# A graph and attention layer on one core: maxima over partitions by TensorE, tiles normalized two ahead, and the key bias inside the key product

## The chip, the cores and the metric

The kernel runs on one core of a Trainium2 chip. Its time is the device time of one launch in microseconds (us). A core has TensorE (PE, with its weight loads as PEld), VectorE (DVE), ScalarE (ACT), GpSimd (POOL) and SyncE (SP, which issues most transfers). They run side by side and meet only at semaphores, and each runs its own instructions in order. Smaller is better.

## The reference, cut to what matters

The change lies in what is computed first: the normalized rows, the key features and the moments of keys with rows.

```python
xn = _layernorm(x, axis=-1)                      # 6250 nodes x 256, no gain or bias
x = x + gnn(xn, edges (src, dst sorted), ...) + mix(xn, ...)
x = x + ffn(_layernorm(x), ...)                  # mixture of experts
# inside mix: attention with linear features, 8 heads of 32
k = xn @ Wk + bk
phi(k) = where(k > 0, k + 1, exp(k))
kv = einsum('blhd,blhe->bhde', phi(k), v)        # v = xn @ Wv + bv
k_sum = phi(k).sum(axis=1)
# inside gnn
agg = segment_sum(xn[src], dst, num_segments=6250)   # 106250 edges, sorted by dst
```

The kernel does not form v for every node: it sums phi(k)ᵀ·[xn, 1] over all nodes (the moments) and applies Wv to that sum afterwards. For the edges it needs, for each of 208 groups of 512 edges, the lowest destination node, because each group is summed into a window of 40 nodes of the accumulator that begins there. The lowest of a group is a minimum over the 128 partitions, made as a maximum of negated numbers. It also needs one flag, whether any edge lies outside its window.

## The kernel before, in words

The program is a row of blocks with a barrier between them: front, mixer, rest of the edges, graph layer, routing, experts. Only the front (`front_phase`, L201 to L557) is touched. It goes over 49 tiles of 128 rows, in 7 groups of 7 tiles. For a tile t:

- SyncE loads x a group at a time into one of two buffers (`load`, L287). Load b+2 is issued when the last tile of group b has been normalized, so the buffer is free.
- VectorE takes the statistics of each tile (`stats`, L383), and once per group turns them into scales (`scales`, L389: seven aggregations, then twelve dependent small steps for 1/sqrt). `normalize` (L397) writes the normalized tile to `xnb`.
- ScalarE rounds it to fp16 (`high`, L484), and GpSimd makes the fp16 remainder (L349): the two are the table that the edges gather from.
- TensorE transposes the tile into psT (L538). ScalarE saves it twice (L502 and L503), and GpSimd makes its low part `xs_stage` (L355). The transposed tile is double buffered, and ScalarE writes tile t only when GpSimd has made the low part of tile t-2.
- TensorE multiplies it with wk into psK (`keys`, L541), VectorE adds the key bias, which lies in all 128 partitions, into `kb` (`keys`, L407 to L412), ScalarE makes exp and relu of `kb` (L509, L510), VectorE combines them into `kphi` (L418), and TensorE adds kphiᵀ·[xn, 1] into psM (`moments`, L550).

Each engine has its order written out by hand, as a loop over steps s. In step s VectorE does `normalize(s)`, the statistics of the next group (from its fourth tile on), a piece of work on the edges (`prepare_edges`), `keys(s-2)` and `feature_map(s-3)`. TensorE does `transposes(s)`, `keys(s-1)` and `moments(s-4)`. A wait in one of these rows holds everything behind it on that engine.

The two maxima over partitions are done by GpSimd, by the collective `partition_all_reduce` (L359 after the table part of tile 2 and the low part of tile 1; L377 at turn 32), which leaves the result in all partitions. GpSimd also clears the accumulator in two halves (L361 at turn 8, L366 at turn 16) and makes the low parts of the mixer's weights (L369, L374, turns 22, 24 and 27).

SyncE stores the normalized rows and the table per group, and the transposed tiles per four. Its loop is in order: the store of four transposed tiles waits for GpSimd's low part of the last of them, and the load of x stands behind it in the queue when its group ends later.

Of the kernel before, what the change touches and what calls it, by code (L numbers as in the profile page):

```python
# [37 lines left out]
AX = mybir.AxisListType  # L38
RMAX = bass.bass_isa.ReduceOp.max

P = 128
# [159 lines left out]
def front_phase(nc, io, sb, psum, sem, edges, accT, ident, src_t, dst_rel, base_i, flag_i, iota_w, wq, w1, colb,  # L201
# [6 lines left out]
    CHUNKS = -(-TILES // C)  # L208

    LAST_CUTS = (TILES - 4, TILES - 2)  # L210
    assert B % 2
# [6 lines left out]
    with ExitStack() as ctx:  # L218
        wk = sb(ctx, "wk", [P, K2, D])
        bk = sb(ctx, "bk", [P, D])  # L220
        xin = sb(ctx, "xin", [P, 2, T, D])
# [4 lines left out]
        xsb = sb(ctx, "xs_stage", [P, 2, 2, K2, C * P], F32R)  # L226
        kb = sb(ctx, "kb", [P, 2, D])
        ek = sb(ctx, "ek", [P, 2, D])
# [17 lines left out]
        anyout = sb(ctx, "anyout", [P, 1])  # L246
        anyall = sb(ctx, "anyall", [P, 1])
        psT = psum(ctx, "psT", [P, 2, 512])
# [16 lines left out]
        made = sem(ctx, "made")  # L265
        to_reduce = sem(ctx, "to_reduce")
        reduced = sem(ctx, "reduced")
        nstep = sem(ctx, "nstep")
# [6 lines left out]
        k_ready = sem(ctx, "k_ready")  # L275
        kb_ready = sem(ctx, "kb_ready")
        ek_ready = sem(ctx, "ek_ready")
# [59 lines left out]
        def _(pool):  # L337
# [3 lines left out]
                               base=0, pattern=[[-1, P]], channel_multiplier=1).then_inc(made, 1)  # L341
            pool.memset(xnb[:, :, :, D:D + 1], 1.0).then_inc(made, 1)
            pool.iota(iota_w[:], [[1, W]], base=0, channel_multiplier=0, allow_small_or_imprecise_dtypes=True)
            for t in range(TILES + 1):
# [6 lines left out]
                if t:  # L351
# [4 lines left out]
                                       ALU.subtract).then_inc(lowT_ready, 1)  # L356
                if t == 2:
                    pool.wait_ge(to_reduce, 1)
                    pool.partition_all_reduce(nbase[:], low[:], P, RMAX).then_inc(reduced, 1)  # L359
                elif t == 8:  # L360
                    pool.memset(accT[:, 0, :], 0.0)  # L361
                elif t == 13:
                    pool.wait_ge(xs_out[0], 16)
                    pool.dma_start(xs[:], io["xs_dram"][:, :, :, 0:GN].bitcast(F32R)).then_inc(xs_in, 16)
                elif t == 16:
                    pool.memset(accT[:, 1, :], 0.0)  # L366
                elif t == 22:
                    pool.wait_ge(raw_high, 1)
                    pool.tensor_tensor(wq[:, 1, :, :].rearrange("p k d -> p (k d)"), wq_raw,  # L369
                                       wq[:, 0, :, :].rearrange("p k d -> p (k d)").bitcast(F32), ALU.subtract)  # L370
                elif t in (24, 27):
                    k = (t - 24) // 3
                    pool.wait_ge(raw_high, 2)
                    pool.tensor_tensor(w1[:, 1, k, :], w1_raw[:, k * FF:(k + 1) * FF], w1[:, 0, k, :].bitcast(F32), ALU.subtract)  # L374
                elif t == 32:
                    pool.wait_ge(to_reduce, 2)
                    pool.partition_all_reduce(anyall[:], anyout[:], P, RMAX).then_inc(reduced, 1)  # L377

        @block.vector
        def _(dve):  # L380
# [40 lines left out]
            def lowest_nodes():  # L421
# [3 lines left out]
                step(nc.vector.tensor_reduce(low[:], dst_f[:].rearrange("p (s c) -> p s c", c=CPS), AX.X, ALU.min))  # L425
                nc.vector.tensor_scalar(low[:], low[:], -1.0, None, ALU.mult).then_inc(to_reduce, 1)

            def prepare_edges(s):

                if s == 10:  # L430
                    dve.wait_ge(reduced, 1)
                    dve.wait_ge(edges_in, 16)
                    step(nc.vector.scalar_tensor_tensor(out=nbase[:], in0=closed[:], scalar=-1.0, in1=nbase[:],
                                                        op0=ALU.mult, op1=ALU.min))
# [14 lines left out]
                elif s == 19:  # L449
                    nc.vector.tensor_reduce(anyout[:], outside[:], AX.X, ALU.max).then_inc(to_reduce, 1)  # L450
                elif s == 20:
                    step(nc.vector.scalar_tensor_tensor(out=dst_rest[:], in0=dst_f[:], scalar=BIG, in1=outside[:],
                                                        op0=ALU.add, op1=ALU.mult))
                elif s == 24:
                    nc.vector.tensor_scalar(dst_rest[:], dst_rest[:], -BIG, None, ALU.add).then_inc(rest_ready, 1)
                elif s == 40:
                    dve.wait_ge(reduced, 2)
                    step(nc.vector.tensor_copy(flag_i[:], anyall[:]))

            for t in range(T):  # L460
                stats(t)
            dve.wait_ge(w_in[1], 16)
            for s in range(TILES + 3):
                if s < TILES:
                    if s % T == 0:
                        scales(s // T)
                    normalize(s)
                for j in ((), (), (), (0, 1), (2, 3), (4, 5), (6,))[s % T]:
                    t = (s // T + 1) * T + j
                    if t < TILES:  # L470
                        stats(t)
# [12 lines left out]
        def _(act):  # L484
# [20 lines left out]
            def exponentials(t):  # L505
                act.wait_ge(kb_ready, t + 1)
                if t >= 2:
                    act.wait_ge(kphi_ready, t - 1)
                nc.scalar.activation(ek[:, t % 2, :], kb[:, t % 2, :], ACT.Exp)  # L509
                nc.scalar.activation(rk[:, t % 2, :], kb[:, t % 2, :], ACT.Relu).then_inc(ek_ready, 1)  # L510

# [19 lines left out]
        def _(pe):  # L531
# [26 lines left out]

            pe.wait_ge(made, 2)
# [1500 lines left out]
```

## Time and profile before

| | |
|---|---|
| time, median of 3 runs | 1810.94 us (1806.64 to 1811.08) |
| the profiled execution | 1808.89 us, span 1806.8 us |
| PE, PEld busy | 1575.1 us (87%), 1307.9 us (72%) |
| DVE busy | 1157.5 us (64%) |
| ACT busy | 717.1 us (40%) |
| POOL busy | 1107.9 us (61%) |
| mean granted clock of TensorE | 0.944 of full |
| the front's last work on TensorE | ends at 176.5 us |
| the mixer's first work on TensorE | starts at 179.3 us |

```profile
## 2 busy tenths in 40 slices
PE   3677688999899988099999999999999966999996
PEld 2556577777777777078888888888888855888885
DVE  5976688887788885324444455444454444999998
...
POOL 3655777777777777257777676677664003566663
PEclk8889799999999998589999999999999987999998
```

A digit is the busy share of a fortieth of the span (45.2 us) in tenths, and for PEclk the clock that TensorE was granted, in tenths of full speed. The front is the first four digits. In the trace's timeline a row gives the start, the duration, the engine, the line, the operation with its output and inputs, and in brackets how long the engine sat idle before it and what ended that.

### The profile page before, as it was taken

The numbers are of one execution on the slowest core, as the hardware profiler recorded it, in microseconds if no ns is written. First come the engines' busy times: TensorE is split into PE (matmuls) and PEld (weight loads), VectorE is DVE, ScalarE is ACT, GpSimd is POOL, SyncE is SP. The second block draws the span as 40 slices with busy tenths as digits, with TensorE's granted clock in tenths as the row PEclk, the third lists the DMA queues.
The fourth block names the chain that finished last, engine by engine and source line by source line (L and its number), as shares of the span: only waits on it lengthen the run. The fifth ranks groups of instructions, "written<-read, shape, count | busy, mean of one in ns | idle before, by whom it ended". The sixth has DMA issues, their size and how long they took to land. (4 is left out here: it accounts for less than half of the span.)

```text
span 1806.8 us, 30388 instructions
## 1 busy us (share of the span) xinstructions
PE 1575.1 (87%) x10606; PEld 1307.9 (72%) x10606; DVE 1157.5 (64%) x2830; ACT 717.1 (40%) x1343; POOL 1107.9 (61%) x1088
## 2 busy tenths in 40 slices
PE   3677688999899988099999999999999966999996
PEld 2556577777777777078888888888888855888885
DVE  5976688887788885324444455444454444999998
ACT  3545454545555553222232222322223324444442
POOL 3655777777777777257777676677664003566663
PEclk8889799999999998589999999999999987999998
DMA  5575545544444443534445444454443112111111
GB/s 188 186 246 203 172 137 148 165 139 145 140 136 137 141 131 111 189 104 135 139 141 158 138 137 145 123 158 143 133 147 101 35 32 79 32 45 46 46 46 47
DMA packets 129810, 226.91 MB, mean 126 GB/s; under 512 B 16041, under 2 KB 93839, under 8 KB 129423
## 3 DMA queue, kind: packets, MB, share of 16 engines
q0 software_dynamic: 53664, 134.71, 25.9%
q1 hardware_dynamic: 76015, 90.49, 15.2%
q8 instruction: 77, 1.26, 0.3%
q14 instruction: 54, 0.44, 0.1%
HBM read 179.82 MB, written 45.32 MB: 125 GB/s over the span
## 5 line engine op out<-in xcount | busy, mean ns | idle before, releaser
L588 POOL DMA_INDIRECT ring<-table_dram,src_t x832 | 827.1, 994 | 318.3 <-issue 238.9
L1617 PE MATMUL psF<-h_split,w_ih 128*128 128x500 f32 (+1 forms) x1872 | 434.0, 386 | 2.0 <-DVE h_split L1493 2.0
L1617 PEld LDWEIGHTS psF<-h_split,w_ih 128*128 128x128 f32 x1872 | 337.3, 189 | 63.2 <-DVE h_split L1493 2.5
L1861 POOL TENSOR_TENSOR hg_split<-hg,hg_split 128x500 fp32r<-128x500 f32 (+1 forms) x104 | 146.0, 1414 | 117.6 <-ACT hg_split L1889 117.5
L614 PEld LDWEIGHTS psG<-oh,ring 128*128 128x128 f16 x3328 | 100.0, 97 | 144.8 <-issue 137.2
L614 PE MATMUL psG<-oh,ring 128*128 128x40 f16 x3328 | 119.1, 181 | 95.6 <-issue 46.9
L1137 PE MATMUL psF<-x_split,w 128*128 128x500 f32 (+1 forms) x624 | 176.0, 429 | 0.0
L1974 PE MATMUL psF<-z_split,e 128*128 128x500 f32 (+1 forms) x624 | 149.0, 385 | 16.4 <-DVE z_split L1904 16.4
L1152 PE MATMUL psN<-w,ff_split 128*125 128x256 f32 x1200 | 156.1, 286 | 4.3 <-DVE ff_split L1017 2.6
L1152 PEld LDWEIGHTS psN<-w,ff_split 128*125 128x125 f32 x1200 | 146.5, 187 | 7.0 <-DVE ff_split L1017 3.8
L1985 PE MATMUL psN<-e,hg_split 128*125 128x512 f32 x400 | 144.0, 397 | 1.3
L1137 PEld LDWEIGHTS psF<-x_split,w 128*128 128x128 f32 x624 | 121.4, 208 | 30.4 <-issue 11.0
L1974 PEld LDWEIGHTS psF<-z_split,e 128*128 128x128 f32 x624 | 111.9, 191 | 37.6 <-issue 16.5
L629 DVE TENSOR_TENSOR accT<-accT,psG 128x80 f32 x208 | 48.6, 234 | 115.3 <-PE psG L614 63.7
L1987 PE MATMUL psN<-e,hg_split 128*125 128x256 f32 x400 | 111.9, 280 | 0.0
L1437 ACT ACTIVATE gi<-psF,gnn_cols 128x500 f32<-128x500 f32 (+1 forms) x52 | 34.5, 663 | 185.9 <-PE psF L1617 185.9
L856 ACT ACTIVATE ff_hidden<-psF,colb 128x500 f32<-128x500 f32 (+1 forms) x104 | 68.8, 662 | 96.1 <-DVE ff_split L1017 60.7
L1541 DVE TENSOR_TENSOR gi<-gi,gg 128x500 f32<-128x500 f32 (+1 forms) x52 | 34.2, 658 | 101.8 <-ACT gg L1437 101.8
L1888 ACT ACTIVATE hg<-psF,e1b 128x500 f32<-128x500 f32 (+1 forms) x104 | 69.0, 664 | 73.4 <-PE psF L1974 61.6
L1549 DVE TENSOR_TENSOR hl<-go,gi 128x500 f32<-128x500 f32 (+1 forms) x52 | 33.2, 659 | 98.8 <-ACT gi L1451 98.8
L1630 PE MATMUL psN<-w_fc,hl 128*125 128x256 f32 x400 | 92.1, 384 | 1.7 <-DVE hl L1549 1.7
L1985 PEld LDWEIGHTS psN<-e,hg_split 128*125 128x125 f32 x400 | 74.1, 185 | 23.5 <-DVE ym L1927 4.3
(196 smaller groups left out, 2756.7 us busy)
## 6 DMA issues: line engine op xcount, KB each, us to landing
ring<-table_dram,src_t POOLq DMA_INDIRECT x832
xs_dram<-xs_stage SPq DMA_DIRECT2D x12, 1024.0 KB, 5.1
xs<-xs_dram POOLq DMA_DIRECT2D x12, 1000.0 KB, 6.0
g_xs<-xs_dram POOLq DMA_DIRECT2D x12, 1000.0 KB, 10.3
xin<-in_x SPq DMA_DIRECT2D x7, 896.0 KB, 7.5
xng<-xn_dram SPq DMA_DIRECT2D x12, 500.0 KB
s_dram<-rows_sum SPq DMA_DIRECT2D x12, 500.0 KB
s1g<-s_dram SPq DMA_DIRECT2D x12, 500.0 KB
```

The costliest lines, as they stand in the source:

```text
L588: pool.indirect_dma_start(out=self.ring[:, t % RING, c, :], out_offset=None, in_=self.table[:, :], in_offset=bass.IndirectOffsetOnAxis(ap= ...
L614: last = self.nc.tensor.matmul(psG[:, t % 2, k * W:(k + 1) * W], self.ring[:, t % RING, c, cut:cut + P], self.oh[:, t % OH, c, :], start=( ...
L856: nc.scalar.activation(fh[:, s % 2, 0:n], psF[:, pos % F, 0:n], ACT.Relu, bias=colb[:, B1 + s:B1 + s + 1])
L1137: last = nc.tensor.matmul(psF[:, pos % F, 0:n], w1[:, wp, k, s * P:(s + 1) * P], x1_s[:, xp, k, 0:n], start=(k == 0 and (wp, xp) == PARTS[0]),
L1152: last = nc.tensor.matmul(psN[0:SUB, p, s % 2, :], ff_s[:, fp, k, s * SUB:(s + 1) * SUB], w2[:, wp, k, :], start=(k == 0 and (fp, wp) == P ...
L1617: last = nc.tensor.matmul(psF[:, pos % F, 0:n], w_ih[:, wp, k, x * DH + m * P:x * DH + (m + 1) * P], h_s[:, xp, k, 0:n], start=(k == 0 and ...
L1630: last = nc.tensor.matmul(psN[0:SUB, s % 2, j, :], hl[:, k, cut:cut + SUB], w_fc[:, k, :], start=(k == 0), stop=(k == HM - 1))
L1861: pool.tensor_tensor(h_s[:, 1, m, 0:n], hx[:, m % 2, 0:n], h_s[:, 0, m, 0:n].bitcast(F32), ALU.subtract).then_inc(h_low, 1)
L1888: nc.scalar.activation(hx[:, m % 2, 0:n], psF[:, m % F, 0:n], ACT.Gelu, bias=bias)
L1974: last = nc.tensor.matmul(psF[:, m % F, 0:n], e1[:, wp, m // HM, k, (m % HM) * P:(m % HM + 1) * P], z_s[:, half, xp, k, 0:n], start=(k == ...
L1985: nc.tensor.matmul(psN[0:SUB, j, :], h_s[:, 0, m, j * SUB:(j + 1) * SUB], e2[:, m, :, :].rearrange("p t d -> p (t d)"), start=(m == 0), st ...
L1987: last = nc.tensor.matmul(psN[0:SUB, j, 0:D], h_s[:, 1, m, j * SUB:(j + 1) * SUB], e2[:, m, 0, :], start=False, stop=(m == TILES - 1))
```

## The change

There are three parts, all in the front.

First, the maxima. For the groups' lowest nodes TensorE transposes the [128, 208] array in two pieces of 104 columns into a new PSUM tile psE, VectorE takes the maximum along the free axis ([104, 2]), multiplies an identity with it (`diag`), and TensorE multiplies a matrix of ones with that, which puts each maximum in all 128 partitions. The flag is one transpose and one maximum, and is kept in partition 0 alone. Both collectives are gone from GpSimd.

Second, VectorE normalizes two tiles ahead: in step s it does `normalize(s+2)`, with the statistics and scales that belong to it moved along; the steps run from -2.

Third, the key bias. It is split into a rounded and a remaining part in two partitions (`split_bias`, five small VectorE instructions at the start), and TensorE adds it as the first product of each key accumulation, with a stationary [2, 128] of ones. VectorE's addition and `kb` are gone; ScalarE reads psK directly, and TensorE may write psK again only when ScalarE has read it (`ek_ready`), not when VectorE has.

```diff
-            sp.dma_start(bk[:], io["mix_bkv"][:, 0:D]).then_inc(w_in[1], 16)
+            sp.dma_start(bk[:, 0, :], io["mix_bkv"][0:2, 0:D]).then_inc(w_in[1], 16)   # now ahead of load(0)
...
+            pool.memset(ones[:], 1.0).then_inc(made, 1)
...
-                if t == 2:
-                    pool.wait_ge(to_reduce, 1)
-                    pool.partition_all_reduce(nbase[:], low[:], P, RMAX).then_inc(reduced, 1)
-                elif t == 32:
-                    pool.wait_ge(to_reduce, 2)
-                    pool.partition_all_reduce(anyall[:], anyout[:], P, RMAX).then_inc(reduced, 1)
...
-            def keys(t):
-                dve.wait_ge(k_ready, t + 1)
-                if t >= 2:
-                    dve.wait_ge(ek_ready, t - 1)
-                nc.vector.tensor_tensor(kb[:, t % 2, :], psK[:, t % 2, 0:D], bk[:], ALU.add).then_inc(kb_ready, 1)
+            def split_bias():
+                dve.wait_ge(w_in[1], 16)
+                dve.wait_ge(made, 1)
+                step(nc.vector.tensor_copy(bk_high[:], bk[:, 0, :]))
+                step.start(nc.vector.tensor_tensor(bk[:, 0, :], bk[:, 0, :], bk_high[:].bitcast(F32), ALU.subtract))
+                step.start(nc.vector.tensor_scalar(bk[:, 1, :], bk_high[:].bitcast(F32), ident[0:2, 0:1], None, ALU.mult))
+                step.wait()
+                nc.vector.scalar_tensor_tensor(out=bk_s[:], ...).then_inc(bias_ready, 1)
+                nc.vector.tensor_scalar(ones_s[:], ident[0:2, :], 0.0, 1.0, ALU.mult, ALU.add).then_inc(bias_ready, 1)
...
+                if s == 6:
+                    dve.wait_ge(low_t, 1)
+                    step(nc.vector.tensor_reduce(lowest[:], psE[0:HALF, 0, 0:2 * P]..., AX.X, ALU.max))
+                elif s == 7:
+                    for c in range(2):
+                        nc.vector.tensor_scalar(diag[:, c, :], ident[0:HALF, 0:HALF], lowest[:, c:c + 1], None, ALU.mult
+                                                ).then_inc(diag_ready, 1)
+                elif s == 10:
+                    dve.wait_ge(nbase_ps, 1)
...
-            for s in range(TILES + 3):
-                if s < TILES:
-                    if s % T == 0:
-                        scales(s // T)
-                    normalize(s)
+            split_bias()
+            for s in range(-AHEAD, TILES + 3):
+                n = s + AHEAD
+                if n < TILES:
+                    if n % T == 0:
+                        scales(n // T)
+                    normalize(n)
...
-                if 2 <= s < TILES + 2:
-                    keys(s - 2)
...
             def exponentials(t):
-                act.wait_ge(kb_ready, t + 1)
+                act.wait_ge(k_ready, t + 1)
...
             def keys(t):
                 pe.wait_ge(xT_saved, t + 1)
                 if t >= 2:
-                    pe.wait_ge(kb_ready, t - 1)
+                    pe.wait_ge(ek_ready, t - 1)
+                nc.tensor.matmul(psK[:, t % 2, 0:D], ones_s[:], bk_s[:], start=True, stop=False)
                 for k in range(K2):
                     last = nc.tensor.matmul(psK[:, t % 2, 0:D], xTf[:, t % 2, k, :], wk[:, k, :],
-                                            start=(k == 0), stop=(k == K2 - 1))
+                                            start=False, stop=(k == K2 - 1))
...
+                if s == 4:
+                    pe.wait_ge(low_ready_all, 1)
+                    for c in range(2):
+                        last = nc.tensor.transpose(psE[0:HALF, 0, c * P:(c + 1) * P], low[:, c * HALF:(c + 1) * HALF], ident[:])
+                    last.then_inc(low_t, 1)
+                elif s == 9:
+                    pe.wait_ge(diag_ready, 2)
+                    for c in range(2):
+                        last = nc.tensor.matmul(psE[:, 1, c * HALF:(c + 1) * HALF], ones[:], diag[:, c, :], start=True, stop=True)
+                    last.then_inc(nbase_ps, 1)
+                elif s == 30:
+                    pe.wait_ge(any_ready, 1)
+                    nc.tensor.transpose(psE[0:1, 0, 0:P], anyout[:], ident[:]).then_inc(any_t, 1)
```

How the rows stand on VectorE after the first set of scales, before the change (xnb is a normalized tile, st statistics, kb key plus bias, kphi the key features):

```order
L404 TENSOR_SCALAR xnb<-xin,mv,rstd 128x256 x2
L424 CAST dst_f<-dst_t 128x832
L425 TENSOR_REDUCE low<-dst_f 128x208
L426 TENSOR_SCALAR low<-low 128x208
L404 TENSOR_SCALAR xnb<-xin,mv,rstd 128x256
L412 TENSOR_TENSOR kb<-psK,bk 128x256
L404 TENSOR_SCALAR xnb<-xin,mv,rstd 128x256
L387 BN_STATS st<-xin 128x6 x2
L412 TENSOR_TENSOR kb<-psK,bk 128x256
L418 SCALAR_TENSOR_TENSOR kphi<-ek,rk 128x256
```

and in the changed kernel, at the same place:

```order
L410 TENSOR_SCALAR xnb<-xin,mv,rstd 128x256 x4
L393 BN_STATS st<-xin 128x6 x2
L435 CAST dst_f<-dst_t 128x832
L436 TENSOR_REDUCE low<-dst_f 128x208
L437 TENSOR_SCALAR low<-low 128x208
L410 TENSOR_SCALAR xnb<-xin,mv,rstd 128x256
L393 BN_STATS st<-xin 128x6 x2
L410 TENSOR_SCALAR xnb<-xin,mv,rstd 128x256
L393 BN_STATS st<-xin 128x6 x2
L429 SCALAR_TENSOR_TENSOR kphi<-ek,rk 128x256
L410 TENSOR_SCALAR xnb<-xin,mv,rstd 128x256
L393 BN_STATS st<-xin 128x6
```

Four tiles are normalized ahead of the work on the edges (L435 to L437) where there were two, and no kb row stands between kphi and the next tile.

On TensorE, from the third tile on, before:

```order
L538 MATMUL psT<-ident,xnb 128x128 x2
L546 MATMUL psK<-wk,xT_full 128x256 x2
L538 MATMUL psT<-ident,xnb 128x128 x2
L546 MATMUL psK<-wk,xT_full 128x256 x2
L555 MATMUL psM<-xnb,kphi 128x257 x2
L538 MATMUL psT<-ident,xnb 128x128 x2
L546 MATMUL psK<-wk,xT_full 128x256 x2
L555 MATMUL psM<-xnb,kphi 128x257 x2
```

and after:

```order
L556 MATMUL psT<-ident,xnb 128x128 x2
L563 MATMUL psK<-bk_split,ones_split 128x256
L565 MATMUL psK<-wk,xT_full 128x256 x2
L585 MATMUL psE<-ident,low 104x128 x2
L556 MATMUL psT<-ident,xnb 128x128 x2
L563 MATMUL psK<-bk_split,ones_split 128x256
L565 MATMUL psK<-wk,xT_full 128x256 x2
L574 MATMUL psM<-xnb,kphi 128x257 x2
```

The bias product L563 stands ahead of each key product, and the two transposes into psE (L585) ahead of the fifth tile's.

On GpSimd, around the first collective (two rows of L359, and one L349 ISA row behind them), before:

```order
L355 TENSOR_TENSOR xs_stage<-xT_full,xs_stage 128x2x128
L349 TENSOR_TENSOR xhl<-xnb,xhl 128x256
L355 TENSOR_TENSOR xs_stage<-xT_full,xs_stage 128x2x128
L359 ISA
L359 ISA nbase<-low 128x208
L349 ISA
L349 TENSOR_TENSOR xhl<-xnb,xhl 128x256
L355 TENSOR_TENSOR xs_stage<-xT_full,xs_stage 128x2x128
```

and after:

```order
L367 TENSOR_TENSOR xs_stage<-xT_full,xs_stage 128x2x128
L361 TENSOR_TENSOR xhl<-xnb,xhl 128x256
L367 TENSOR_TENSOR xs_stage<-xT_full,xs_stage 128x2x128
L361 TENSOR_TENSOR xhl<-xnb,xhl 128x256
L367 TENSOR_TENSOR xs_stage<-xT_full,xs_stage 128x2x128
```

The table parts and the low parts follow one another there with nothing between.

## Rows read from the trace of the kernel before

**Rows 1.** Stretches, TensorE: start:end length, busy (records), granted clock, DMA share, GB/s.
```profile
12.24:20.54 8.30, 7.77 (x31) 1.00 0.56 199
20.54:41.14 20.60, 5.91 (x22) 0.67 0.28 83
41.14:88.92 47.78, 32.12 (x141) 0.92 0.59 202
88.92:112.11 23.19, 17.44 (x71) 0.87 0.79 251
112.11:130.01 17.90, 15.88 (x70) 0.91 0.63 212
130.01:158.31 28.30, 16.19 (x70) 0.82 0.52 182
158.31:177.00 18.69, 18.21 (x90) 1.00 0.85 296
```

**Rows 2.** Waits of the first 178 us: total us, times, longest.
```profile
PE psT L538 <- DVE xnb L404: 40.4, 13, 12.2
...
PE psK L546 <- ACT xs_stage L503: 22.3, 3, 12.7
...
POOL xhl L349 <- issue: 15.0, 2, 7.6
...
POOL anyall L377 <- issue: 6.0, 1, 6.0
POOL nbase L359 <- issue: 5.5, 1, 5.5
```

**Rows 3.** TensorE timeline after the first collective: start, us, engine, line, operation, [idle].
```profile
33.60 0.79 PE L546 MATMUL psK<-wk,xT_full 128*128 128x256 f32 x1 [12.69 <-ACT xs_stage L503]
```

**Rows 4.** Timeline of one tile late in the front, TensorE and ScalarE.
```profile
166.17 0.38 PE L538 MATMUL psT<-ident,xnb 128*128 128x128 f32 x2
...
166.39 1.03 PE L546 MATMUL psK<-wk,xT_full 128*128 128x256 f32 x4
...
167.44 0.42 ACT L510 ACTIVATE rk<-kb 128x256 f32<-128x256 f32 x1
...
168.12 0.38 PE L538 MATMUL psT<-ident,xnb 128*128 128x128 f32 x2
```

**Rows 5.** VectorE timeline, a tile with two sets of statistics.
```profile
118.62 0.81 DVE L404 TENSOR_SCALAR xnb<-xin,mv,rstd 128x256 f32<-128x256 f32 x1
...
120.02 0.40 DVE L412 TENSOR_TENSOR kb<-psK,bk 128x256 f32<-128x256 f32 x1
120.34 0.56 DVE L418 SCALAR_TENSOR_TENSOR kphi<-ek,rk 128x256 f32<-128x256 f32 x1
120.83 0.81 DVE L404 TENSOR_SCALAR xnb<-xin,mv,rstd 128x256 f32<-128x256 f32 x1
```

**Rows 6.** VectorE timeline, ends of the scale chain of one group.
```profile
126.53 0.57 DVE L392 BATCH_NORM_AGGREGATE mv<-st 128x2 f32<-128x6 f32 x7
...
129.54 0.41 DVE L404 TENSOR_SCALAR xnb<-xin,mv,rstd 128x256 f32<-128x256 f32 x1
```

**Rows 7.** Groups by form, split fp32 product of the mixer's second layer: busy, mean ns.
```profile
L1152 PE MATMUL psN<-w,ff_split 128*125 128x256 f32 x1200 | 156.1, 286 | 4.3 <-DVE ff_split L1017 2.6 <-DVE ya L951 1.6
```

**Rows 8.** Timeline around the first clearing of the accumulator.
```profile
44.12 6.09 DVE L404 TENSOR_SCALAR xnb<-xin,mv,rstd 128x256 f32<-128x256 f32 x1
...
44.73 5.34 POOL L361 MEMSET accT<- 128x6290 f32 x1
```

**Rows 9.** Groups by form of the front, GpSimd: the weight's low halves.
```profile
L374 POOL TENSOR_TENSOR w<-ring,w 128x1024 fp32r<-128x1024 f32 x2 | 4.8, 2376 | 0.0
```

**Rows 10.** Queue of SyncE: issue of the fourth load of x.
```profile
60.93 0.63 SPq L288 DMA_DIRECT2D xin<-in_x  x1
```

**Rows 11.** DMA issues of 60 to 62 us: KB each, us to landing.
```profile
xin<-in_x SPq DMA_DIRECT2D x1, 896.0 KB, 7.9
```

**Rows 12.** VectorE timeline: the first statistics on that load.
```profile
71.14 0.74 DVE L387 BATCH_NORM_STATS2 st<-xin 128x6 f32<-128x256 f32 x2
```

More of the change, by code:

```diff
@@ L208, in front_phase @@
     CHUNKS = -(-TILES // C)
+    AHEAD = 2
+    HALF = NSG // 2
     LAST_CUTS = (TILES - 4, TILES - 2)
@@ L219, in front_phase @@
         wk = sb(ctx, "wk", [P, K2, D])
-        bk = sb(ctx, "bk", [P, D])
+        bk = sb(ctx, "bk", [2, 2, D])
+        bk_high = sb(ctx, "bk_high", [2, D], F32R)
+        bk_s = sb(ctx, "bk_split", [2, D], F32R)
+        ones_s = sb(ctx, "ones_split", [2, P], F32R)
         xin = sb(ctx, "xin", [P, 2, T, D])
@@ L246, in front_phase @@
         anyout = sb(ctx, "anyout", [P, 1])
-        anyall = sb(ctx, "anyall", [P, 1])
+        anyall = sb(ctx, "anyall", [1, 1])
+        lowest = sb(ctx, "lowest", [NSG // 2, 2])
+        diag = sb(ctx, "diag", [NSG // 2, 2, NSG // 2])
+        ones = sb(ctx, "front_ones", [NSG // 2, P])
+        psE = psum(ctx, "psE", [P, 2, 512])
         psT = psum(ctx, "psT", [P, 2, 512])
@@ L265, in front_phase @@
         made = sem(ctx, "made")
-        to_reduce = sem(ctx, "to_reduce")
-        reduced = sem(ctx, "reduced")
+        low_ready_all = sem(ctx, "lowest_ready")
+        low_t = sem(ctx, "lowest_t")
+        diag_ready = sem(ctx, "diag_ready")
+        nbase_ps = sem(ctx, "nbase_ps")
+        any_ready = sem(ctx, "any_ready")
+        any_t = sem(ctx, "any_t")
         nstep = sem(ctx, "nstep")
@@ L275, in front_phase @@
         k_ready = sem(ctx, "k_ready")
-        kb_ready = sem(ctx, "kb_ready")
+        bias_ready = sem(ctx, "bias_ready")
         ek_ready = sem(ctx, "ek_ready")
@@ L425, in lowest_nodes @@
                 step(nc.vector.tensor_reduce(low[:], dst_f[:].rearrange("p (s c) -> p s c", c=CPS), AX.X, ALU.min))
-                nc.vector.tensor_scalar(low[:], low[:], -1.0, None, ALU.mult).then_inc(to_reduce, 1)
+                nc.vector.tensor_scalar(low[:], low[:], -1.0, None, ALU.mult).then_inc(low_ready_all, 1)
             def prepare_edges(s):
-                if s == 10:
-                    dve.wait_ge(reduced, 1)
+                if s == 6:
+                    dve.wait_ge(low_t, 1)
+                    step(nc.vector.tensor_reduce(lowest[:], psE[0:HALF, 0, 0:2 * P].rearrange("p (c n) -> p c n", c=2), AX.X, ALU.max))
+                elif s == 7:
[4 more added lines that the diff above has]
+                    dve.wait_ge(nbase_ps, 1)
                     dve.wait_ge(edges_in, 16)
-                    step(nc.vector.scalar_tensor_tensor(out=nbase[:], in0=closed[:], scalar=-1.0, in1=nbase[:],
+                    step(nc.vector.scalar_tensor_tensor(out=nbase[:], in0=closed[:], scalar=-1.0, in1=psE[:, 1, 0:NSG],
                                                         op0=ALU.mult, op1=ALU.min))
@@ L449, in prepare_edges @@
                 elif s == 19:
[L450 removed]
+                    nc.vector.tensor_reduce(anyout[:], outside[:], AX.X, ALU.max).then_inc(any_ready, 1)
                 elif s == 20:
@@ L455, in prepare_edges @@
                     nc.vector.tensor_scalar(dst_rest[:], dst_rest[:], -BIG, None, ALU.add).then_inc(rest_ready, 1)
-                elif s == 40:
-                    dve.wait_ge(reduced, 2)
-                    step(nc.vector.tensor_copy(flag_i[:], anyall[:]))
+                elif s == 34:
+                    dve.wait_ge(any_t, 1)
+                    step(nc.vector.tensor_reduce(anyall[:], psE[0:1, 0, 0:P], AX.X, ALU.max))
+                    step(nc.vector.tensor_copy(flag_i[0:1, :], anyall[:]))
+            split_bias()
             for t in range(T):
                 stats(t)
-            dve.wait_ge(w_in[1], 16)
-            for s in range(TILES + 3):
-                if s < TILES:
-                    if s % T == 0:
-                        scales(s // T)
-                    normalize(s)
[L468 to L471, printed above, removed]
+            for s in range(-AHEAD, TILES + 3):
[4 more added lines that the diff above has]
+                    normalize(n)
+                    for j in ((), (), (), (0, 1), (2, 3), (4, 5), (6,))[n % T]:
+                        t = (n // T + 1) * T + j
+                        if t < TILES:
+                            stats(t)
                 if s == 1:
@@ L557, in moments @@
                 last.then_inc(acc_done, 1)
-            pe.wait_ge(made, 2)
+            pe.wait_ge(made, 3)
+            pe.wait_ge(bias_ready, 2)
             pe.wait_ge(w_in[0], 16)
             for s in range(TILES + 4):
+                if s == 4:
[11 more added lines that the diff above has]
+                    nc.tensor.transpose(psE[0:1, 0, 0:P], anyout[:], ident[:]).then_inc(any_t, 1)
                 if s < TILES:
```

10 lines of the change are left out of this document (5 added, 5 removed).

## The prediction

> **What bounds the kernel now.** I first read the share of busy time by slices: TensorE is the busiest engine from the fifth slice on, but in the first four, the front, no engine is near full. The reader is to see there that the front is a stage of waits. A barrier ends it, so what it loses is lost whole, and nothing behind it depends on how it ran. So I stay with the first 177 us. The stretches of [rows 1] begin and end at a tile's transposes: those of tiles 0, 5, 7, 21, 28, 35 and 42, the last one holding tiles 42 to 48 and the drain. TensorE is busy for 113.5 us of 164.8. The worst is 20.54 to 41.14, two tiles in 20.6 us.
>
> The list of waits says for whom: 40.4 us of TensorE's idle time is ahead of the transposes, for VectorE's normalized tile, and 22.3 us ahead of the key product [rows 2]. GpSimd itself sat 15.0 us in two waits with nothing to wait for, behind the two collectives, and 6.0 and 5.5 us ahead of them [rows 2]. The key product of tile 4 stood 12.69 us idle, until 33.60 [rows 3]: ScalarE could not save a transposed tile, since GpSimd had not made the low part of the tile two before.
>
> Where nothing of that kind disturbs, TensorE is full: from one pair of transposes to the next 1.95 us (166.17 to 168.12), at the higher clock level [rows 4]. In tiles with two sets of statistics and GpSimd at work it is VectorE that sets the pace, 2.21 us from one normalize to the next, 0.40 of it for the bias [rows 5]. Between groups comes the scale chain, 3.0 us from the aggregations (126.53) to the first normalize (129.54), in which VectorE gives TensorE nothing [rows 6].
>
> **The bias product, the one thing that costs.** It is one product of 256 columns per tile, 49 in all, in the single-pass type. The trace of before has no such product with two rows of contraction. From below: the split products of the same 256 columns take 156.1 us for 1200, 0.130 us each [rows 7]. From above: one record of the key product, 1.03 / 4 = 0.26 us [rows 4]. It is of the first kind in type and columns, so I take 0.13, and a tile on TensorE becomes 2.08 us. For 49 tiles the two ends are 6.4 and 12.6 us. The two transposes and two small products for the maxima and the one for the flag are five fp32 pieces, at about 0.2 us each by the pair of transposes in [rows 4]: 1.0 us in all, within the rounding of the stretches below.
>
> **The bias leaves VectorE.** 0.33 us per tile from start to start (120.02 to 120.34) [rows 5] makes 2.21 into 1.88 us, below TensorE's 2.08. So in these tiles TensorE is next to limit, and the gain there is only 0.13 us a tile.
>
> psK is now free when ScalarE's relu is done instead of VectorE's sum. In [rows 4] the relu of a tile starts at 167.44 and takes 0.42, ending at 167.86; the next key product would start at 168.12 + 0.22 = 168.34. That leaves 0.5 us, so I cost this wait at nothing. Queued behind it are the moments, and for them wait VectorE's next feature map and normalize.
>
> **Two tiles ahead.** When the scale chain runs, TensorE has two tiles in hand. The feature map stands behind the chain on VectorE, though, as the rows of the order show (L429 after the scales). It is needed for the moments about two tiles, 4.2 us, after the step begins, and comes after 3.0 + 0.6 + 0.4 us: hidden by a hair in an even stretch, and in the first group, which has little work in flight yet, late by some 1.2 us (my estimate from the same durations). The cover would be gone if the step began late, and then the lateness would be exposed one for one.
>
> **The sum, by stretches of [rows 1].**
> - Start: the small load of the bias is now issued ahead of the first x. An issue took 0.63 us [rows 10]; +0.6. The five small operations lie in the wait for x. The stretch 12.24 to 20.54 stays as it is, since the work on the edges holds it; 0.
> - 20.54 to 41.14: two tiles at 2.08 and the 1.2 us of the first scales are 5.4 instead of 20.6: -15.2.
> - 41.14 to 88.92, fourteen tiles: 14 x 2.08 = 29.1. GpSimd's clearing of the accumulator takes 5.34 us, and VectorE's normalize beside it lasts 6.09 instead of 0.4 [rows 8]. GpSimd's low parts and the feature map are both blocked, with 1 to 1.5 us of slack, so I take 4 us for each of the two clearings. Another 2.4 us I give to the lower clock behind them and to the added work on the edges. 39.5 instead of 47.8: -8.3.
> - 88.92 to 112.11, seven tiles: 14.6, plus GpSimd's two weight pieces of 2.38 us [rows 9], which hold VectorE and the low parts, at 2 us each: 18.5 instead of 23.2: -4.7.
> - 112.11 to 130.01: 14.6 and 0.4 for unevenness, 15 instead of 17.9: -2.9.
> - 130.01 to 158.31 has the second collective; again 15 instead of 28.3: -13.3.
> - 158.31 to 177: seven bias products, 0.9; +1 with rounding.
> - The loads of x come later than they are wanted. The fourth load was issued at 60.93 [rows 10], landed 7.9 us later [rows 11], and its first statistics ran at 71.14 [rows 12]: a lead of 10.2 us. Its place in SyncE's queue stays behind the store of four transposed tiles, which waits for GpSimd and so for TensorE's tiles. But the statistics move two tiles up (4.2 us), and the scale chain (3.0) no longer lies between. That leaves 3.0 us against 7.9, short by 4.9. About 3 us of it is covered, as TensorE has normalized tiles and finished feature maps in hand. The next load is placed alike, the others better. +3 in all.
>
> Together -39.8 us. The span becomes 1767.0, and the profiled execution's 1808.89 becomes 1769.1; the median of the runs before is 2 us above that execution, so 1770.
>
> [...]
>
> **Rivals.**
>
> A, the loads bound the front. The shortfalls of 4.9 us are exposed in full for two loads, and a third (the seventh) is short by 2, so 12 instead of 3. And since the front then moves the same bytes in three quarters of the time, at a DMA share already of 0.79 to 0.85 in two stretches [rows 1], each landing is longer by perhaps 2 us, three times: 6 more. 1770 + 15 = 1785. For it speaks the in-order queue; against it that two stretches run at 0.63 and 0.59 or less, with room.
>
> B, better cover. Everything behind the fifth tile runs at TensorE's pace except for the two clearings. 44 tiles x 2.08 = 91.5, plus 8, plus 1.2 for the first group, plus a drain of 4.5, from 21.1: the front ends at 126 instead of 177. 1809 - 51 = 1758. Against it: VectorE needs some 14 us per group of 14.6 (four tiles with statistics at up to 1.88, three without at about 1.2, and 3.0 for the chain), which leaves no room for the work on the edges or for weights.
>
> C, the waits on GpSimd are only half the collectives'. Those behind them, 15.0 us [rows 2], would remain if GpSimd must fetch something for its next operation in any case. 1770 + 14 = 1784. For it: the row names no releaser. Against it: the same operations ran without such a wait before the first collective. [...]
>
> D, slower. The key product waits for ScalarE in every tile. If the bank comes free late, transposes, moments and VectorE's feature map all wait in a ring, and the price is 49 times the wait. From 39.8 / 49 = 0.8 us of wait per tile on the change loses. With 1.2 us per tile, three more pieces of ScalarE like its relu of 0.42, it would be +59 - 40, so 1829. For it: ScalarE has four other pieces ahead of that relu in each tile. Against it stand the 0.5 us of slack of [rows 4].
>
> **How the numbers follow.** The forecast, 1770, gets 0.66, with a range of its own of 1764 to 1777. A 0.16, B 0.10, C 0.04, D 0.02, and 0.02 for what I have not seen. The unknown cost of the bias product is at most 6.2 us more, and the clearings could cost their full 5.34 each [rows 8]. The range reaches towards B and A without taking in their ends: 1761 to 1784. What a measurement of this kernel can tell from no change is about 0.3%, 5.4 us. Faster by more than that are all of the forecast, A, B and C, and most of the rest: 0.97. Within it 0.01, slower 0.02.
>
> **What the profile after would show.** GpSimd has no idle time without a releaser in the front, and TensorE's key product no wait of 12 us: else C. The bias product's group has 49 records; the step from one tile's transposes to the next in an even stretch is 2.05 to 2.1 us, not 2.2. TensorE's wait ahead of the transposes for xnb falls from 40 us to under 10, most of it at the clearings. VectorE waits for x inside the front, in two or three places, by 3 to 6 us: more, or TensorE idle as long, is A. TensorE's key product waiting for ScalarE's relu in most tiles would be D. The last moments end near 138 us. I am wrong if the front ends after 150 or before 128, or if the mixer takes longer than before.

## The result, and the profile after

The changed kernel takes 1786.04 us (median of 4 runs, 1783.22 to 1788.73) against 1808.79 before: ratio 0.9876, 95% interval 0.9853 to 0.9899. It is faster by 23 us, 1.2%. Forecast were 40 us and 1770, in a range up to 1784. The direction held; the size did not. Its profiled execution took 1783.22 us with a span of 1781.1, 25.7 us less than the span before.

The same stretches as in [rows 1], from tile 0's transposes to those of tiles 5, 7, 21, 28, 35 and 42 and to the end of the last moments at 155 (start:end length, busy with records, granted clock, DMA share, GB/s):

```profile
12.40:24.27 11.87, 11.56 (x37) 1.00 0.41 145
24.27:29.17 4.90, 4.90 (x23) 1.00 1.00 288
29.17:73.45 44.28, 38.41 (x159) 0.92 0.70 231
73.45:96.14 22.69, 18.62 (x78) 0.93 0.87 290
96.14:115.32 19.18, 19.18 (x79) 0.91 0.45 145
115.32:132.76 17.44, 17.44 (x78) 1.00 0.75 273
132.76:155.00 22.24, 22.19 (x99) 1.00 0.78 270
```

| stretch, tiles | before | forecast | after |
|---|---|---|---|
| 0 to 5 | 8.3 | 8.3 | 11.9 |
| 5 to 7, first collective | 20.6 | 5.4 | 4.9 |
| 7 to 21, two clearings | 47.8 | 39.5 | 44.3 |
| 21 to 28, weights | 23.2 | 18.5 | 22.7 |
| 28 to 35 | 17.9 | 15 | 19.2 |
| 35 to 42, second collective | 28.3 | 15 | 17.4 |
| 42 to the last moments | 18.7 | 19.7 | 22.2 |

The reader is to see two things. Where the collectives stood, the forecast holds to 0.5 us once and to 2.4 the other time. Everywhere else each stretch is 2.5 to 5 us longer than forecast, where the sum had set 3 us aside for late loads of x, over all of them. And TensorE's busy time equals the length of a stretch from tile 28 on: it no longer waits, and yet seven tiles take 17.4 us, 2.5 each instead of 2.08.

The waits of the first 156 us (total us, times, longest) against [rows 2]:

```profile
PE psT L556 <- DVE xnb L410: 12.4, 1, 12.4
...
ACT ek L527 <- DVE kphi L429: 9.2, 4, 4.2
...
PE psM L574 <- DVE kphi L429: 7.3, 4, 3.5
DVE st L393 <- DMA xin<-in_x: 6.1, 3, 2.8
...
PE psK L563 <- ACT rk L528: 2.6, 1, 2.6
```

GpSimd's waits without a releaser are gone. The 40.4 us of TensorE's waits for normalized tiles are 12.4, all of it the start. What is new is the wait for the feature map. The stage behind the barrier is as it was: from the mixer's first product to the end 1627.4 us before (179.35 to 1806.8) and 1625.4 after (155.72 to 1781.1).

One tile late in the front, which answers to [rows 4]:

```profile
107.69 0.38 PE L556 MATMUL psT<-ident,xnb 128*128 128x128 f32 x2
...
108.00 0.18 PEld L563 LDWEIGHTS psK<-bk_split,ones_split 2*128 2x128 f32 x1 [0.17 <-issue]
108.00 0.38 PE L563 MATMUL psK<-bk_split,ones_split 2*128 2x256 f32 x1
108.31 0.73 PEld L565 LDWEIGHTS psK<-wk,xT_full 128*128 128x128 f32 x4
108.31 1.13 PE L565 MATMUL psK<-wk,xT_full 128*128 128x256 f32 x4
...
109.28 1.03 PE L574 MATMUL psM<-xnb,kphi 128*128 128x257 f32 x4
...
110.15 0.38 PE L556 MATMUL psT<-ident,xnb 128*128 128x128 f32 x2
```

The moments of the tile of [rows 4], before:

```profile
167.25 1.03 PE L555 MATMUL psM<-xnb,kphi 128*128 128x257 f32 x4
```

From transposes to transposes it is 2.46 us instead of 1.95. The bias product begins 0.31 after the transposes, where the key product began 0.22 after them; the key product 0.31 after the bias product; the moments 0.97 after the key product, where it was 0.86. So it costs 0.09 + 0.31 + 0.11 = 0.51 us, and not the 0.13 that one product of 256 columns takes among its like.

The other place is the chain, here in the group at 89 us:

```profile
89.87 2.34 POOL L383 TENSOR_TENSOR w<-ring,w 128x1024 fp32r<-128x1024 f32 x1
89.97 2.27 DVE L122 SCALAR_TENSOR_TENSOR rstd<-tmp,rstd 128x7 f32<-128x7 f32 x1
...
93.80 0.42 DVE L429 SCALAR_TENSOR_TENSOR kphi<-ek,rk 128x256 f32<-128x256 f32 x1
...
94.27 2.08 PE L574 MATMUL psM<-xnb,kphi 128*128 128x257 f32 x4 [3.50 <-DVE kphi L429]
```

GpSimd's piece of the weights (2.34 us) holds a step of the chain (2.27 instead of 0.17). The feature map behind the chain starts at 93.80, and TensorE stands 3.50 us for it and then runs at a granted clock of 0.50 (94.27 to 96.14; its four moments take 2.08 instead of 1.03).

The chain is longer without the weights too, here in the group at 126 us:

```profile
126.24 0.56 DVE L398 BATCH_NORM_AGGREGATE mv<-st 128x2 f32<-128x6 f32 x7
...
127.13 0.67 POOL L361 TENSOR_TENSOR xhl<-xnb,xhl 128x256 f16<-128x256 f32 x1 [1.10 <-ACT xhl L508]
127.25 0.58 DVE L114 TENSOR_SCALAR rstd<-tmp 128x7 int32<-128x7 int32 x1
...
130.99 0.41 DVE L410 TENSOR_SCALAR xnb<-xin,mv,rstd 128x256 f32<-128x256 f32 x1
```

From the aggregations to the normalize it is 4.75 us, where [rows 6] had 3.01, read at a place where GpSimd stood idle. Here GpSimd's table and low parts of the tiles ahead run beside the chain, and four of its twelve small steps end with one of these parts, after 0.54 to 0.65 us instead of 0.17. In the six groups behind the first the chain takes 4.3, 4.0, 5.4, 6.6, 4.8 and 4.8 us, and the feature map ends 5.0 to 7.4 us after the chain began. Before the change five of these six chains took 3.0 us and one, beside a piece of the weights, 5.0.

### The profile page after: what moved, and what is told of

Its sections match the earlier page's. It is cut to its first block and busy times, and to the rows that moved or that the text cites. A ratio compares the mean times of both kernels' runs of the same rounds, so it can differ in the third digit from the quotient of the medians.

```text
span 1781.1 us, 30405 instructions
## 1 busy us (share of the span) xinstructions
PE 1588.2 (89%) x10662; PEld 1312.7 (74%) x10662; DVE 1152.1 (65%) x2790; ACT 710.7 (40%) x1343; POOL 1101.6 (62%) x1087
```

## Experiments

Each time is a median beside runs of the kernel before on the same chip. "Front" is the start of the mixer's first product in the profiled execution: 179.35 before, 155.72 in the changed kernel.

| run | time, us | ratio to before, interval | even tile on TensorE | front |
|---|---|---|---|---|
| changed kernel | 1786.0 | 0.9876 [0.9853, 0.9899] | 2.46 | 155.7 |
| no bias product | 1776.1 | 0.9823 [0.9803, 0.9843] | 1.95 | 149.6 |
| bias product, 128 rows | 1778.2 | 0.9834 [0.9816, 0.9851] | 2.07 | 152.3 |
| bias product in fp32, 2 rows | 1799.8 | 0.9951 [0.9932, 0.9970] | 2.77 | 173.0 |
| bias on VectorE, two ahead | 1790.8 | 0.9891 [0.9861, 0.9921] | 1.95 | 164.2 |
| maxima only | 1787.6 | 0.9891 [0.9872, 0.9910] | 1.95 | 159.1 |
| changed, none ahead | 1803.4 | 0.9968 [0.9955, 0.9982] | 2.46 | 174.5 |
| 128 rows, map first | 1776.0 | 0.9821 [0.9802, 0.9840] | 2.07 | 148.6 |
| and loads earlier | 1774.5 | 0.9813 [0.9796, 0.9831] | 2.07 | 149.6 |
| 128 rows, pieces | 1772.6 | 0.9799 [0.9775, 0.9823] | 2.07 | 143.2 |
| 128 rows, map first, pieces | 1767.2 | 0.9762 [0.9739, 0.9784] | 2.07 | 138.1 |

**Without the bias product.** This version leaves the key bias out.

```diff
-                nc.tensor.matmul(psK[:, t % 2, 0:D], ones_s[:], bk_s[:], start=True, stop=False)
-                                            start=False, stop=(k == K2 - 1))
+                                            start=(k == 0), stop=(k == K2 - 1))
```

> The changed kernel without the bias product (the key bias is left out of the computation). In the changed kernel an even tile takes 2.455 us on TensorE against 1.95 before, 0.505 more, and 49 x 0.505 is 24.7 us. Theory P (the price of the bias product is the whole of what the prediction missed): the tile falls back to 1.95 us, the front shortens by 18 to 22 us (VectorE and GpSimd take over as limit in some tiles), about 1766 us. Rival R (TensorE's tile is long because psK waits for ScalarE or because of VectorE's order): the tile stays above 2.2 us and the time above 1776.

The tile fell to 1.95 us, but the front only by 6.1 us. The rest came back as waits:

```profile
PE psM L573 <- DVE kphi L429: 24.1, 10, 4.9
ACT ek L527 <- DVE kphi L429: 20.0, 9, 4.9
```

In the changed kernel these were 7.3 and 9.2 us. So the tile is what theory P gave, and the time (1776.1 for its 1766) is not: the long tile had hidden a second loss.

**With 128 rows of contraction.**

```diff
-        bk_s = sb(ctx, "bk_split", [2, D], F32R)
-        ones_s = sb(ctx, "ones_split", [2, P], F32R)
+        bk_s = sb(ctx, "bk_split", [P, D], F32R)
+        ones_s = sb(ctx, "ones_split", [P, P], F32R)
...                                                   # two more VectorE instructions make rows 2 to 127 of bk_s zero
```

> The same bias product with 128 rows of contraction instead of 2 (rows 2 to 127 of the bias are zero, the result is the same). Theory N (narrow: a product of two rows does not let the weights around it load ahead): the tile falls to 2.06 to 2.1 us, and the time to about 1770. [...]

TensorE with its weight loads (PEld) over one tile:

```profile
108.39 0.38 PE L558 MATMUL psT<-ident,xnb 128*128 128x128 f32 x2
108.50 0.19 PEld L565 LDWEIGHTS psK<-bk_split,ones_split 128*128 128x128 f32 x1
108.52 0.37 PE L565 MATMUL psK<-bk_split,ones_split 128*128 128x256 f32 x1
108.61 0.75 PEld L567 LDWEIGHTS psK<-wk,xT_full 128*128 128x128 f32 x4
...
110.46 0.38 PE L558 MATMUL psT<-ident,xnb 128*128 128x128 f32 x2
```

2.07 us, as theory N said. The same product costs 0.12 us. The load for it begins at 108.50, while the transposes of 108.39 still run, and the key product's at 108.61, 0.09 after the bias product's start. In the changed kernel both began only with their products (108.00 and 108.31). The product is of the same single-pass type here as there, between the same fp32 products, so the loss isn't the type's. The time fell by 8 us and no more, again for the map:

```profile
PE psM L576 <- DVE kphi L431: 22.5, 10, 4.3
```

**In fp32 with two rows.**

```diff
-        bk_s = sb(ctx, "bk_split", [2, D], F32R)
-        ones_s = sb(ctx, "ones_split", [2, P], F32R)
+        bk_s = sb(ctx, "bk_split", [2, D])
+        ones_s = sb(ctx, "ones_split", [2, P])
```

> The bias product as an ordinary fp32 product with two rows of contraction (two records of 0.215 us instead of one of 0.107). [...] Theory N (narrow): the passes add to the lost overlap, 2.455 + 0.32 or about 2.8 us a tile, time about 1800.

```profile
111.41 0.38 PE L556 MATMUL psT<-ident,xnb 128*128 128x128 f32 x2
111.72 0.29 PEld L563 LDWEIGHTS psK<-bk_split,ones_split 2*128 2x128 f32 x2 [0.17 <-issue]
111.72 0.69 PE L563 MATMUL psK<-bk_split,ones_split 2*128 2x256 f32 x2
...
112.34 1.13 PE L565 MATMUL psK<-wk,xT_full 128*128 128x256 f32 x4
```

0.62 us from the bias product's first pass to the key product. Between the two passes of two rows the load does go ahead: both loads are done 0.29 us after the first began. What is lost is lost at the two borders to products of 128 rows. 2.77 a tile and 1800 us, near what N gave (2.8), though all products around are now of one type. Without a loss two passes would add 0.43 (2 x 0.215, where 0.215 is a quarter of the 0.86 that four records of the key product took before); they add 0.82, 0.39 more. The 0.107 of the expectation was the author's estimate, half of 0.215; what the runs show is 0.12, with 128 rows. The single pass adds 0.51 where 128 rows add 0.12, also 0.39 more.

**With 64 rows**, one execution.

```diff
+        bk_s = sb(ctx, "bk_split", [64, D], F32R)
+        ones_s = sb(ctx, "ones_split", [64, P], F32R)
...                                                   # rows 2 to 63 of bk_s made zero
```

> The bias product with 64 rows of contraction (62 of them zero). [...]

Open was whether 64 rows cost what 2 rows cost, about 2.46 us a tile, or what 128 rows cost, 2.07.

```profile
110.26 0.38 PE L558 MATMUL psT<-ident,xnb 128*128 128x128 f32 x2
110.57 0.38 PE L565 MATMUL psK<-bk_split,ones_split 64*128 64x256 f32 x1
110.89 1.13 PE L567 MATMUL psK<-wk,xT_full 128*128 128x256 f32 x4
...
112.72 0.38 PE L558 MATMUL psT<-ident,xnb 128*128 128x128 f32 x2
```

The full price, 0.32 us to the key product, 2.46 a tile; 1786.67 us. So it isn't the two rows alone: 64 rows cost what two rows cost.

**Behind the key products**, one execution.

```diff
-                nc.tensor.matmul(psK[:, t % 2, 0:D], ones_s[:], bk_s[:], start=True, stop=False)
                 for k in range(K2):
...
+                last = nc.tensor.matmul(psK[:, t % 2, 0:D], ones_s[:], bk_s[:], start=False, stop=True)
```

> The narrow bias product behind the two key products instead of ahead of them, so it stands between a key product and the moments. Theory N: both borders remain, the price is the same, 2.4 to 2.5 us a tile. Rival: the price came from its place behind the short transposes and ahead of a wait, then under 2.3 us.

2.46 us a tile again, 1783.22 us. The place does not matter; the two borders do.

**Bias back on VectorE, two tiles ahead kept.**

```diff
+                nc.vector.tensor_tensor(kb[:, t % 2, :], psK[:, t % 2, 0:D], bk[:], ALU.add).then_inc(kb_ready, 1)
...
+                if 2 <= s < TILES + 2:
+                    keys(s - 2)
...
-                nc.scalar.activation(ek[:, t % 2, :], psK[:, t % 2, 0:D], ACT.Exp)
+                nc.scalar.activation(ek[:, t % 2, :], kb[:, t % 2, :], ACT.Exp)
...
-                nc.tensor.matmul(psK[:, t % 2, 0:D], ones_s[:], bk_s[:], start=True, stop=False)
```

> The bias is back on VectorE (an addition into kb, as before), with the maxima by TensorE and the tiles two ahead kept. Theory P: TensorE's tile is 1.95 us again; VectorE is the limit in tiles with two sets of statistics (2.2 us); the front ends 12 to 18 us earlier than in the changed kernel, 1768 to 1774 us. Rival R (VectorE was the engine that mattered, and its relief was worth more than the product costs): slower than the changed kernel's 1786.

Theory P's tile was right and its time was not: 1790.8 us. Rival R is not shown by that either, since the interval (0.9861 to 0.9921) overlaps that of the changed kernel. With the addition behind the chain in VectorE's step as well, TensorE waited for it, and a load of x that came late held both:

```profile
PE psK L560 <- DVE kb L416: 34.9, 11, 8.2
DVE st L391 <- DMA xin<-in_x: 16.4, 3, 8.4
```

One of these waits for x was 8.42 us, with TensorE 8.18 us idle behind it.

**Maxima only:** the edit of the run before, and with it

```diff
-    AHEAD = 2
+    AHEAD = 0
```

> Only the first part of the change: the maxima by transposes on TensorE; the bias on VectorE and no tiles ahead, as before. The two collectives held the front for 12.7 and 9.4 us of TensorE's idle time, with the lower clock behind them. Theory M (the maxima are the gain, the other two parts give nothing net): 1784 to 1788 us, as the whole change. Rival: the other parts carry a good part of the gain, so this is 1792 or more.

Theory M held: 1787.6 us, within the intervals of the whole change. By the front, 20.3 of the 23.6 us are the maxima's.

**None ahead:** that line alone, in the changed kernel.

> The changed kernel with no tile normalized ahead (maxima by TensorE and the narrow bias product stay). Against the changed kernel this is the value of the two tiles ahead. By the prediction's sum the scale chains are covered with them and cost about 2 us of TensorE's time per group without, six times, and half a tile where weights are split: 12 to 16 us more, 1798 to 1802. If the feature map behind the chain gives that back anyway, 1788 or less.

1803.4 us, just above the 1798 to 1802 that the sum gave. So with the bias product the two tiles ahead are worth 17 us, and what they mostly buy back is the product: from maxima only to this is +16 us. Running ahead is also what lengthens the chain. Here it is as in the kernel before, 3.0 to 3.4 us in five of the six groups and 5.0 in the one beside a piece of the weights. In the group at 125 us the aggregations start at 125.29 and the normalize at 128.31.

**Feature map first,** with the bias product of 128 rows.

```diff
                 n = s + AHEAD
+                if s >= 3:
+                    feature_map(s - 3)
                 if n < TILES:
...
                 prepare_edges(s)
-                if s >= 3:
-                    feature_map(s - 3)
```

> The wide bias product, and on VectorE the feature map of a step moved ahead of the scale chain and the normalize of that step. In the wide version TensorE waited 22.5 us for the feature map, ten times, by up to 4.3 us. Theory F (the map stood behind a chain of 3 us and more, and this is what the two tiles ahead did not cover): TensorE's wait for the map falls below 8 us, and the time to 1762 to 1768. Rival (VectorE is simply full): the wait moves to another instruction and the time stays at 1778.

```profile
PE psT L558 <- DVE xnb L410: 22.6, 8, 12.4
...
PE psM L576 <- DVE kphi L431: 1.4, 2, 1.0
```

TensorE's waits for the map came to 1.4 us in all. It waited instead for what stands behind the chain now (12.4 of the 22.6 us are the start) and once, 4.5 us, for `diag`, which stood beside the first clearing. 2 us are gained by the medians, within the intervals, and 3.6 at the front, where theory F gave 10 to 16: the order alone moves the wait, as the rival said. It lies longest, 4.20 us, where a piece of the weights (2.34 us, from 89.95) holds a step of the chain (2.27 us, from 90.05), as in the changed kernel.

**Loads of x two tiles earlier in SyncE's order, on top.**

```diff
+                if (t + 1 + AHEAD) % T == 0 and (t + AHEAD) // T + 2 < B:
+                    sp.wait_ge(xn_ready, t + 1 + AHEAD)
+                    load((t + AHEAD) // T + 2)
...
-                    if (t + 1) % T == 0 and b + 2 < B:
-                        load(b + 2)
```

> The version before this one, with the loads of x issued as soon as the tiles are normalized, two tiles earlier in SyncE's order than the store of the four transposed tiles. The wide version waited 5.6 us for x (2.8 of it at the very start). Theory L (late loads cost little here): within 2 us of the version before. Theory A (they bound the front once the rest is out of the way): 3 to 6 us faster than it.

1774.5 us, the same within the intervals. There was little to gain: in the version without this edit VectorE waits for x only ahead of the first tile (2.0 us), not inside the front.

**GpSimd's long operations in pieces.**

```diff
-                if t == 8:
-                    pool.memset(accT[:, 0, :], 0.0)
+                if 8 <= t < 24:
+                    h, i = divmod(t - 8, 8)
+                    pool.memset(accT[:, h, i * 787:min(ACC, (i + 1) * 787)], 0.0)
...                                                   # the low parts of wq in 2 pieces, of w1 in 8, turns 24 to 33
```

First on the version with 128 rows, then on that with the map first as well:

> The wide bias product, and GpSimd's two clearings of the accumulator (5.34 us each) and the low parts of the weights (2 x 2.35 and 1.27 us) cut into 16 and 10 pieces over the turns 8 to 33. Theory H (long pieces on GpSimd hold VectorE and the low parts of the transposed tiles): TensorE's gaps at the clearings and at the weights go, 8 to 12 us less than the wide version's 1778. Rival (GpSimd and VectorE share the same time anyway, so pieces only spread the stall): within 3 us of 1778.

> As the run before, and with the feature map ahead of the scale chain in VectorE's step. With the map first alone TensorE then waited for the normalized tile behind the chain, 10 us, mostly where the chain was held by a piece of GpSimd's. If both causes are apart: the front is 49 tiles of 2.07 us and little else, it ends near 138 us, 1762 to 1766 us. Rival: no better than the pieces alone.

The pieces alone bring 5.5 us by the medians (9.1 at the front), less than the 8 to 12 of theory H and with intervals that just touch. With the map first it is 11 us (14.2 at the front), clear of the intervals, and 1767.2 us, close above the 1762 to 1766 expected, is faster than both kernels. The waits of that version:

```profile
PE psT L558 <- DVE xnb L410: 24.6, 8, 12.4
```

For the map it waited 0.6 us, once. 12.4 of the 24.6 us are the start. The other twelve are the six chains behind the first (0.8 to 3.0 us each, and 0.2 once elsewhere), which take 3.6 to 5.2 us here and which two tiles of 2.07 do not cover. The front ends at 138.1, and the prediction's sum puts it at 139.5 (179.3 less 39.8). That is not the same front: the sum held 12 us for the two clearings and the two pieces of the weights, which this version has cut up, and nothing for the chains behind the first, which cost 12. Only the tile of 2.07 is the one that the prediction had drawn; that the lengths agree is luck.

## Why the prediction was wrong

Its likeliest case was 1770 and its range ended at 1784; it came out at 1786. Point by point:

- What bounds the kernel, and the maxima: right. The stretch of the first collective came to 4.9 us for a forecast 5.4, and the waits on GpSimd went whole, so rival C is out.
- The start, +0 for tiles 0 to 5: too little by 3.6. It was not the work on the edges that held it but TensorE, busy for 11.56 of its 11.87 us; in the last version above, with the tile of 2.07, the stretch takes 9.3.
- **The bias product, 0.13 us a tile: wrong, the first failed step.** It costs 0.51, outside both of its bounds. The bound from above, 0.26, came from the records of products that all have 128 rows of contraction, and so left out what the product does to the weight loads on both sides of it. 49 tiles times 0.38 us are 19 us of TensorE's time that the sum had not.
- **Two tiles ahead, "hidden by a hair": wrong, the second failed step.** The sum let the feature map be done 4.0 us after the chain began, with the chain at 3.0 [rows 6], against two tiles, 4.2. But that row was read with GpSimd idle. In the changed kernel GpSimd works beside the chain, which takes 4.0 to 6.6 us in every group behind the first, and the map is done after 5.0 to 7.4. The two errors overlap. With the right tile the wait for the map is 22.5 us, ten times by 1.0 to 4.3, 13.1 us of it behind the six chains; with the long one it is 7.3, and so the right tile alone gives 3.5 us of front. On top of it the map first gives 3.6, the pieces 9.1, and both 14.2, 17.6 in all.
- Bias off VectorE: the 0.33 us a tile did go, but TensorE had been full in even tiles at 1.95 [rows 4], and what the product takes there is added to the tile in full. That the bias would have been cheaper on VectorE, two tiles ahead, is not shown (1790.8 against 1786.0).
- psK freed by ScalarE: right. One wait, 2.6 us, behind the second clearing. Rival D is out.
- The clearings, 4 us each: too much for the first and too little for the second. The transposes of tile 11 came 1.0 us late around the first, tile 20's 4.6 us behind the second, with another 1.1 for tile 21 at a lower granted clock (0.59 on the mean from 69 to 73 us). A further 2.7 went ahead of tile 14, in a wait for the map behind a chain, and 0.4 ahead of tile 9 to the products for the maxima. VectorE's normalize beside the first clearing took 5.23 us beside 5.34, where one with no such neighbour takes 0.41 [rows 6]. In the two versions with pieces, a piece of a clearing takes about 0.75 us and the longest single normalize of the front 1.50 and 1.51; the front is 9.1 and 10.6 us shorter.
- Loads of x, +3: more than can be seen. The fourth load still had 7.9 us from its issue (44.94) to its first statistics (52.85), and VectorE did not wait there. Inside the front it waited 0.7 us once and 2.8 once, and TensorE's tiles kept their 2.46 past both. With the tile of 2.07 and the map first it did not wait for x inside the front at all. Rival B, 1758, was not reached either, nor with the map first and the pieces. Rival A is out for this kernel, though with the bias on VectorE it came up once, by 8.4 us.

Of the signs that the prediction named, GpSimd's idle time, the 49 records of the bias product and the waits for ScalarE came as it said. TensorE's wait for normalized tiles fell from 40.4 to 12.4, not under 10: all of it is the start, which the forecast had overlooked, and nothing stands at the clearings. The step was 2.46 and not 2.05 to 2.1, and the last moments end at 155, not near 138, behind the 150 from which the prediction called itself wrong.

## What to carry to other kernels

An operation moved to the engine that is already back to back has to be priced by what it does to its neighbours there, and not by its own columns. A product of few rows of contraction among products of 128 is such a case: padded with zeros to 128 rows it cost 0.12 us here instead of 0.51. When tiles are computed ahead, ask for every consumer of the step, not only for the one that waited before, and price a chain of short steps as it runs beside busy neighbours, not as it ran when one of them stood idle. And long operations on GpSimd were worth cutting here, with VectorE's chain of short dependent steps beside them: 5.5 us by the medians.

## What the runs showed of the hardware

I had not expected that the height of a product (its rows of contraction) would decide whether the weight loads beside it overlap. A single-pass product of 256 columns takes 0.12 us of a tile with 128 rows and 0.51 with 64 or with 2, and a two-pass one with 2 rows takes 0.82 (2.77 - 1.95). What is lost is lost at the two borders, 0.39 us in both types; that it is not the type or the place follows from the four versions that altered it. It need not be 128 rows, though. The products for the maxima have 104 rows and lose nothing on the side of the moments, 0.87 us from the moments to them (33.21 to 34.08) for the 0.86 between products of 128 rows, in the changed kernel:

```profile
33.21 1.03 PE L574 MATMUL psM<-xnb,kphi 128*128 128x257 f32 x4
33.87 0.63 PEld L590 LDWEIGHTS psE<-diag,front_ones 104*128 104x128 f32 x4
34.08 0.59 PE L590 MATMUL psE<-diag,front_ones 104*128 104x104 f32 x4
34.40 0.26 PEld L556 LDWEIGHTS psT<-ident,xnb 128*128 128x128 f32 x2
```

Their first load begins at 33.87, while the moments still run, and the load of the transposes at 34.40, while they run themselves. Where between 64 and 104 rows it changes was not measured.

Loads of 128 rows did run beside products of 128 rows (108.50 and 108.61 above), and the load of two rows beside the product of two rows (the fp32 version, both loads done in 0.29 us). Loads of 128 rows next to a product of 2 or 64 rows did not: the key product's began with its product, at 108.31 in the changed kernel and at 110.88 with 64 rows. In this kernel loads overlapped where the heights were alike or nearly so, 104 beside 128.
